# A two-layer transformer step on one core: the bias rows and weights of its front, and the order of additions and lower halves in its last layer

## The chip, the core and the metric

The kernel runs on one core of a Trainium2 chip. TensorE (PE) multiplies matrices, VectorE (DVE) and ScalarE (ACT) work element by element, GpSimd (POOL) does part of that work, and SyncE (SP) issues transfers, as ACT does at the start. Each engine takes its own instructions in order and waits at semaphores for the others. The metric is the device time of one execution in microseconds; the median of three runs stands for the kernel, and one execution is profiled.

## The reference

A layer norm, then attention and a feed-forward part side by side, added to the input; then the same with other forms of both. Cut to what the change touches:

```python
x = x + attention0(norm(x)) + ffn0(norm(x))     # x: 2 x 1024 x 256, all f32
#   attention0: 16 heads, v = einsum('bpd,hde->bphe', xn, W_V) + b_V
#   ffn0: its weights are looked up, w = lut[idx], 16 values
x = x + attention1(norm(x)) + ffn1(norm(x))
#   ffn1: h = relu(xn @ ternary(w_fc).T) ** 2; y = h @ ternary(w_proj).T
#   attention1: the queries times one gate per column and 4 x 512 rows, out-projected
```

## The kernel before

The 2048 rows lie as 16 tiles of 128 in `acc`. Products in f32 precision are made from halves: `hi` is a value rounded by ACT to the fast product type, `lo` is the rest, value minus `hi`, and each product is hi by hi, hi by lo and lo by hi.

The front (`front_block`) has four x chunks g of four tiles. For each, DVE takes `statistics(g)`, ACT the root (`roots`), DVE `normalise`; PE transposes the chunk into two PSUM banks (`transposes`, 16 of 128x128 for two chunks), ACT rounds them to `xt_hi` (`upper`), DVE makes `xt_lo` (`lower`). The values of 16 heads are made in four quarters q of four heads. For a quarter, the weights `raw_v` are loaded, ACT rounds them to `wv_hi`, POOL makes `wv_lo`; a bias row is loaded with one element from each of 512 places into rows 0 and 32 of `vb_raw`, ACT rounds it and DVE makes its lower half, so that a product with `ones_v` adds it. `values(n)`, n = 16q + t, makes tile t of quarter q with seven products of 128x512 into bank n % 4 of `down`; ACT copies it out to `v_out` and SP stores it.

While the value products run, the looked-up weights are made in twelve pieces m: DVE takes the bits of the index, ACT makes six candidates and POOL two, DVE selects among them. ACT's list has one copy of a value product behind each of the candidates 1 to 5 of a piece, so the two go in step. Then come the gate, up and down products of the feed-forward part, the heads, which the change does not touch, and the last layer (`back_block`).

In the last layer the hidden units are made in 20 pieces n of 128 units by 512 rows, five to a chunk g. PE makes the product (`hidden`), ACT takes `relu(n)`, DVE multiplies the two for the square (`b_h`), ACT rounds it (`hidden_upper`) and POOL makes the lower half (`hidden_lower`). `outputs(n)`, two for each chunk, multiplies halves by the gate and by `w_proj`; `add_output(n)` on DVE adds the result to `acc` in three instructions, and SP stores two tiles. PE's order is hidden 0 to 9, then for g from 0 to 3 the two outputs of chunk g and the burst of five pieces of chunk g + 2. `outputs(n)` waits for `out_done` of n - 2 (its bank) and for all lower halves of its chunk. POOL also adds a row (`add_row`) to each chunk.

DVE's order at the tail, before:

```python
            for n in range(10, NH):
                hidden(n)
                if n >= 2 * HT and n % HT == HT - 1:
                    for k in range(2):
                        add_output(2 * (n // HT - 2) + k)
```

and ACT's: `relu(n + 1)` always ahead of `hidden_upper(n)`, so piece 9 is rounded after the relu of piece 10.

Of the kernel before, what the change touches and what calls it, by code (L numbers as in the profile page):

```python
# [82 lines left out]
def front_block(nc, x, idx, lut, b_o, w_qkv, v_scr, ident_d, acc, xt_hi, xt_lo, ident, load_first_head):  # L83
# [10 lines left out]
    with ExitStack() as ctx:  # L94
# [25 lines left out]
        vb_raw = sb("f_vb_raw", [P, VW])  # L120
        vb = sb("f_vb", [P, 2, VW], F32R)

        with nc.sbuf_tensor("f_raw_v", [P, KT, VW], F32) as raw_v, \
# [19 lines left out]
        vbraw_in = sem("f_vbraw_in")  # L143
# [41 lines left out]

        def candidate(m, j, cols):
# [5 lines left out]
        def _(sp):  # L192
            x_v = x.rearrange("(g t p) d -> g p t d", p=P, t=TG)

            def load_values(q):

                wait(sp, wvlo_done, q)
                for i in range(4):
                    sp.dma_start(raw_v[:, :, i * DH:(i + 1) * DH],
                                 w_qkv[4 * q + i, :, MV:MV + KT * DH].rearrange("p (k n) -> p k n", k=KT)  # L200
                                 ).then_inc(rawv_in, 16)
                wait(sp, vb_done, q)
                sp.wait_ge(zeroed, 1)
# [27 lines left out]
        def _(act):  # L231
            act.dma_start(lut_sb[:, :], lut[0, :].partition_broadcast(P)).then_inc(lut_in, 16)
            act.dma_start(ident[:, :], ident_d).then_inc(ident_in, 16)
            for i, (a, b) in enumerate(((0, WG), (WG, 2 * WG), (2 * WG, WCOLS))):
                act.dma_start(idx_sb[:, a:b], idx[:, a:b]).then_inc(idx_in[i], 16)
# [13 lines left out]
            def value_weights(q):  # L249

                act.wait_ge(rawv_in, 64 * (q + 1))
# [1767 lines left out]
```

## Time and profile before

| | us |
|---|---|
| median of 3 runs (lowest, highest) | 1274.4 (1272.83, 1274.72) |
| the profiled execution | 1277.39 |
| its span, first to last instruction | 1275.7 |

The page gives for each engine the time in which it was busy in the profiled execution. The order of time lists one engine's instructions with start and duration, alike neighbours merged (x8), and in brackets how long the engine was idle ahead of one and what released it. Matmuls overlap in their pipeline, so the step from start to start is what one costs. The granted clock of TensorE is 1.00 at its higher level (2.4 GHz) and 0.50 at its lower (1.2 GHz).

### The profile page before, as it was taken

How to read it: one execution, taken by the hardware profiler on the slowest of the kernel's cores; microseconds unless marked ns; L12 is line 12 of the kernel's file. 1: busy time of each engine (PE TensorE's matmuls, PEld its weight loads, DVE VectorE, ACT ScalarE, POOL GpSimd, SP SyncE). 2: the span in 40 equal slices, each digit the busy share in tenths (PEclk: the TensorE clock that was granted, in tenths of full speed). 3: DMA queues.
4: the chain of work that ended last, by engine and by line, in shares of the span. 5: the costliest groups of instructions: out<-in, count | busy, mean ns of one | idle time of the engine just before them, and what ended most of it. 6: DMA issues, size and time to landing. Idle time of an engine off the chain costs nothing. (4 is left out here: it accounts for less than half of the span.)

```text
span 1275.7 us, 20950 instructions
## 1 busy us (share of the span) xinstructions
PE 1175.7 (92%) x6402; PEld 984.1 (77%) x6402; DVE 969.0 (76%) x2068; ACT 958.7 (75%) x2036; POOL 954.7 (75%) x953
## 2 busy tenths in 40 slices
PE   2899999869999999999999999999999999857976
PEld 2688788657888888888888888888888887645876
DVE  4887322267999999999989999999999997478524
ACT  1778522248999999999999999999999999626411
POOL 1644332369999999999999999999999998325543
PEclk9999999978999999999999999999999999878788
DMA  6355400001011011010110101101101100030001
GB/s 174 124 165 179 144 1 1 29 1 50 15 37 34 17 51 30 22 34 18 50 34 18 50 15 37 34 18 50 30 22 34 34 21 18 1 104 1 1 17 50
DMA packets 62669, 56.35 MB, mean 44 GB/s; under 512 B 7392, under 2 KB 50784, under 8 KB 62560
## 3 DMA queue, kind: packets, MB, share of 16 engines
q1 hardware_dynamic: 61840, 52.75, 13.8%
q10 hardware_dynamic: 720, 2.27, 0.5%
q8 instruction: 54, 0.88, 0.3%
q14 instruction: 55, 0.45, 0.1%
HBM read 36.13 MB, written 18.87 MB: 43 GB/s over the span
## 5 line engine op out<-in xcount | busy, mean ns | idle before, releaser
L947 POOL TENSOR_TENSOR a_g<-a_g,a_e 128x128 f32<-128x128 f32 (+7 forms) x256 | 361.9, 1430 | 5.4 <-ACT a_e L820 2.7
L1007 DVE CUSTOM_DVE_ANT_0 a_e<-a_scores,a_g 128x128 f32<-128x128 f32 (+7 forms) x256 | 189.9, 756 | 27.3 <-issue 13.6
L1036 DVE SCALAR_TENSOR_TENSOR a_rot_b<-a_bank,a_bias,a_sin 64x512 f32<-64x512 f32 x256 | 192.0, 750 | 3.7
L820 ACT ACTIVATE a_e<-a_e,a_nmax 128x128 f32<-128x128 f32 (+7 forms) x256 | 192.3, 778 | 0.0
L829 ACT ACTIVATE a_e<-a_g 128x128 f32<-128x128 f32 (+7 forms) x256 | 176.1, 688 | 13.0 <-POOL a_g L947 13.0
L1158 PE MATMUL a_bank<-ident,a_g 128*128 128x128 f32 x1152 | 170.2, 275 | 10.1 <-POOL a_g L947 4.0
L972 POOL TENSOR_TENSOR a_qk_lo<-a_rot_a,a_qk_hi 128x512 fp32r<-128x512 f32 x128 | 178.9, 1403 | 0.1
L811 ACT ACTIVATE a_g<-a_scores 128x128 f32<-128x128 f32 (+7 forms) x256 | 162.7, 651 | 17.7 <-PE a_scores L79 13.9
L962 POOL TENSOR_TENSOR a_rot_a<-a_rot_a,a_rot_b 128x512 f32<-128x512 f32 x128 | 165.4, 1292 | 11.8 <-DVE a_rot_b L1036 11.6
L1158 PEld LDWEIGHTS a_bank<-ident,a_g 128*128 128x128 f32 x1152 | 136.2, 141 | 24.0 <-POOL a_g L947 8.6
L77 PE MATMUL a_scores<-a_qk_hi 128*128 128x512 f32 (+3 forms) x384 | 144.2, 376 | 6.5 <-DVE a_top L1007 4.4
L79 PE MATMUL a_scores<-a_qk_hi,a_qk_lo 128*128 128x512 f32 (+3 forms) x384 | 132.7, 346 | 0.0
L78 PE MATMUL a_scores<-a_qk_lo,a_qk_hi 128*128 128x512 f32 (+3 forms) x384 | 132.5, 345 | 0.0
L1090 DVE SCALAR_TENSOR_TENSOR acc<-a_bank,a_rec,acc 128x256 f32<-128x256 f32 x256 | 106.3, 478 | 28.2 <-PE a_bank L1201 28.2
L77 PE MATMUL a_bank<-xt_hi,a_w_hi 128*128 128x512 f32 x256 | 108.3, 423 | 7.7 <-DVE a_rot_b L1036 4.1
L1033 DVE SCALAR_TENSOR_TENSOR a_rot_a<-a_bank,a_bias,a_cos 128x512 f32<-128x512 f32 x128 | 95.4, 745 | 13.9 <-PE a_bank L79 9.9
L1050 DVE TENSOR_TENSOR a_wt_lo<-a_bank,a_wt_hi 128x512 fp32r<-128x512 f32 x128 | 87.8, 686 | 21.7 <-ACT a_wt_hi L864 21.7
L79 PE MATMUL a_bank<-xt_hi,a_w_lo 128*128 128x512 f32 x256 | 102.9, 402 | 0.0
L78 PE MATMUL a_bank<-xt_lo,a_w_hi 128*128 128x512 f32 x256 | 102.8, 401 | 0.0
L939 POOL TENSOR_SCALAR_AFFINE_SELECT a_g<-a_g 128x128 f32<-128x128 f32 x256 | 74.8, 296 | 36.5 <-ACT a_g L811 35.2
L841 ACT ACTIVATE a_qk_hi<-a_rot_a 128x512 fp32r<-128x512 f32 x128 | 79.3, 634 | 19.5 <-POOL a_rot_a L962 18.4
L77 PEld LDWEIGHTS a_scores<-a_qk_hi 128*128 128x128 f32 x384 | 73.4, 191 | 13.9 <-POOL a_qk_lo L972 6.6
(220 smaller groups left out, 3091.0 us busy)
## 6 DMA issues: line engine op xcount, KB each, us to landing
v_scr<-f_v_out SPq DMA_DIRECT2D x64, 256.0 KB, 2.4
a_v<-v_scr SPq DMA_DIRECT2D x32, 512.0 KB, 4.1
a_raw<-in_w_qkv SPq DMA_DIRECT2D x16, 385.5 KB, 3.2
acc<-in_x SPq DMA_DIRECT2D x4, 512.0 KB, 8.9
f_raw_v<-in_w_qkv SPq DMA_DIRECT2D x16, 128.0 KB, 3.2
a_raw_o<-in_w_o SPq DMA_DIRECT2D x16, 128.0 KB, 2.0
out<-acc SPq DMA_DIRECT2D x8, 256.0 KB, 2.1
f_idx<-in_idx ACTq DMA_DIRECT2D x2, 688.0 KB, 9.8
```

Of the source, the lines that this page charges most:

```text
L77: pe.matmul(out, whi, xhi, start=(i == 0), stop=False, **flags)
L78: pe.matmul(out, whi, xlo, start=False, stop=False, **flags)
L79: last = pe.matmul(out, wlo, xhi, start=False, stop=(i == n - 1), **flags)
L811: act.activation(g[:, j % 4, 0:(j + 1) * P], scores[j % 2][:, score_columns(j)], ACT.Sign).then_inc(sign_done, 1)
L820: act.activation(r, r, ACT.Exp, bias=nmax[:, w.batch, t:t + 1], scale=1.0).then_inc(exp_done, 1)
L829: act.activation(e[:, t % 4, 0:(t + 1) * P], g[:, t % 4, 0:(t + 1) * P], ACT.Abs, accum_out=den[:, w.batch, t:t + 1]).then_inc(sum_done, 1)
L947: pool.tensor_tensor(a, a, e[:, t % 4, 0:(t + 1) * P], ALU.mult).then_inc(mult_done, 1)
L962: pool.tensor_tensor(rot_a[:, m % 2, :], rot_a[:, m % 2, :], rot_b[:, m % 2, :], ALU.add).then_inc(rotsum_done, 1)
L972: pool.tensor_tensor(qk_lo[:, w.batch, mat, r], rot_a[:, m % 2, :], qk_hi[:, w.batch, mat, r].bitcast(F32), ALU.subtract).then_inc(qklo_do ...
L1007: dve.tensor_tensor_reduce(e[:, j % 4, 0:(j + 1) * P], scores[j % 2][:, score_columns(j)], g[:, j % 4, 0:(j + 1) * P], SCALE, 0.0, ALU.mul ...
L1036: last = dve.scalar_tensor_tensor(out=rot_b[b:b + 64, m % 2, :], in0=ps[a:a + 64, :], scalar=bias[a:a + 64, mat:mat + 1], in1=sin[a:a + 64 ...
L1158: last = pe.transpose(bank[:, (k - a) * P:(k - a + 1) * P], g[:, t % 4, k * P:(k + 1) * P], ident[:, :])
```

## The change

In the front the bias row is no longer loaded by itself. A quarter's weights come with their bias columns in one transfer (the first one on ACT's queue), and PE multiplies each bias column with the identity, which lays it out as a row in PSUM (`bias_row(q)`); ACT and DVE make its halves from there. The bias product is the last of the seven. The x chunks and then the indices are loaded on SP's queue. The transposes of a chunk stand behind the second product of the chunk before, and ACT's list mixes roots, copies and roundings anew: six copies stand ahead of the candidates.

In the last layer DVE makes the lower halves of odd pieces and adds the rows, the output additions of a chunk stand ahead of the burst, and ACT rounds the last piece of a burst ahead of the next relu.

```diff
             def load_values(q):
                 wait(sp, wvlo_done, q)
-                for i in range(4):
-                    sp.dma_start(raw_v[:, :, i * DH:(i + 1) * DH],
-                                 w_qkv[4 * q + i, :, MV:MV + KT * DH].rearrange("p (k n) -> p k n", k=KT)
-                                 ).then_inc(rawv_in, 16)
-                wait(sp, vb_done, q)
-                sp.wait_ge(zeroed, 1)
-                for row in (0, 32):
-                    sp.dma_start(vb_raw[row:row + 1, :], w_qkv[4 * q:4 * q + 4, :, MV + KT * DH + 2]
-                                 .rearrange("h n -> (h n)").unsqueeze(0),
-                                 allow_slow_non_contiguous=True).then_inc(vbraw_in, 16)
-            sp.dma_start(acc[:, 0:TG, :], x_v[0]).then_inc(x_in[0], 16)
-            sp.dma_start(acc[:, TG:2 * TG, :], x_v[1]).then_inc(x_in[1], 16)
-            load_values(0)
-            for g in range(2, G):
+                sp.wait_ge(brow_done, q)
+                sp.dma_start(raw_v[:, :, :], w_qkv[4 * q:4 * q + 4, :, MV:RAW].rearrange("h p c -> p h c")
+                             ).then_inc(rawv_in, 16)
+            for g in range(G):
                 sp.dma_start(acc[:, g * TG:(g + 1) * TG, :], x_v[g]).then_inc(x_in[g], 16)
+            for i, (a, b) in enumerate(((0, WG), (WG, 2 * WG), (2 * WG, WCOLS))):
+                sp.dma_start(idx_sb[:, a:b], idx[:, a:b]).then_inc(idx_in[i], 16)
...
+            act.dma_start(ident[:, :], ident_d).then_inc(ident_in, 16)
+            act.dma_start(raw_v[:, :, :], w_qkv[0:4, :, MV:RAW].rearrange("h p c -> p h c")).then_inc(rawv_in, 16)
             act.dma_start(lut_sb[:, :], lut[0, :].partition_broadcast(P)).then_inc(lut_in, 16)
-            act.dma_start(ident[:, :], ident_d).then_inc(ident_in, 16)
-            for i, (a, b) in enumerate(((0, WG), (WG, 2 * WG), (2 * WG, WCOLS))):
-                act.dma_start(idx_sb[:, a:b], idx[:, a:b]).then_inc(idx_in[i], 16)
...
                     if j:
-                        if done % T == 4 and done // T + 1 < NG:
-                            value_weights(done // T + 1)
+                        if done in (8, 22, 38):
+                            value_weights((8, 22, 38).index(done) + 1)
+                        if done in (9, 25, 41):
+                            value_bias((9, 25, 41).index(done) + 1)
+                        if done == NV:
+                            continue
                         values(done)
...
-                pe.matmul(o, ones_v[:, :], vb[:, q % 2, :], start=True, stop=False)
                 for kt in range(KT):
...
+                if t == 0:
+                    pe.wait_ge(vb_done, q + 1)
+                pe.matmul(o, ones_v[:, :], vb[:, q % 2, :], start=False, stop=True).then_inc(val_done, 1)
+            def bias_rows(q):
+                pe.wait_ge(rawv_in, 16 * (q + 1))
+                if q:
+                    pe.wait_ge(xt_lo_done, KT * (G - 1 if q == 1 else G))
+                for i in range(4):
+                    last = pe.matmul(bias_row(q)[:, i * DH:(i + 1) * DH], raw_v[:, i, KT * DH + 2:KT * DH + 3],
+                                     ident[:, :], start=True, stop=True)
+                last.then_inc(brow_done, 1)
             pe.wait_ge(ident_in, 16)
             transposes(0)
-            transposes(1)
+            bias_rows(0)
             pe.wait_ge(ones_done, 2)
             for g in range(G):
-                if g == 1:
-                    transposes(2)
-                    transposes(3)
                 pe.wait_ge(xt_lo_done, KT * (g + 1))
                 for t in range(g * TG, (g + 1) * TG):
                     values(t)
+                    if t == g * TG + 1 and g + 1 < G:
+                        transposes(g + 1)
+                    if t == T - 8:
+                        bias_rows(1)
...
             for n in range(NH):
-                if n + 1 < NH:
+                burst_ends = n >= 2 * HT - 1 and n % HT == HT - 1
+                if n + 1 < NH and not burst_ends:
                     relu(n + 1)
                 hidden_upper(n)
+                if n + 1 < NH and burst_ends:
+                    relu(n + 1)
...
-            for n in range(NH):
+            for n in range(0, NH, 2):
                 hidden_lower(n)
-                if n >= 8 and n % 2 == 0 and (n - 8) // 2 < G:
-                    add_row((n - 8) // 2)
...
             hidden(9)
+            hidden_lower(9)
             gate_lower(1)
-            for n in range(10, NH):
-                hidden(n)
-                if n >= 2 * HT and n % HT == HT - 1:
-                    for k in range(2):
-                        add_output(2 * (n // HT - 2) + k)
+            for g in range(G):
+                add_row(g)
+            for g in range(2, G):
+                add_output(2 * g - 4)
+                add_output(2 * g - 3)
+                for n in range(HT * g, HT * (g + 1)):
+                    hidden(n)
+                    if n % 2 == 0 and n > HT * g:
+                        hidden_lower(n - 1)
+                if HT * (g + 1) % 2 == 0:
+                    hidden_lower(HT * (g + 1) - 1)
```

The lower halves of pieces 1, 3, 5 and 7 are likewise put between DVE's other work, that of piece 1 between `hidden(2)` and `differences(1)`.

TensorE's list at the start of the front, before: the transposes of two chunks (into the banks f_gate and f_up), and then the seven products of value tile 0, the bias product (f_vb) first.

```order
L501 MATMUL f_gate<-ident,f_xn 128x128 x8
L501 MATMUL f_up<-ident,f_xn 128x128 x8
L515 MATMUL f_down<-f_vb,f_ones_v 128x512
L517 MATMUL f_down<-f_wv_hi,xt_hi 128x512
L518 MATMUL f_down<-f_wv_lo,xt_hi 128x512
L519 MATMUL f_down<-f_wv_hi,xt_lo 128x512
```

After the change:

```order
L522 MATMUL f_gate<-ident,f_xn 128x128 x8
L551 MATMUL f_down<-ident,f_raw_v 1x128 x4
L538 MATMUL f_down<-f_wv_hi,xt_hi 128x512
L539 MATMUL f_down<-f_wv_lo,xt_hi 128x512
L540 MATMUL f_down<-f_wv_hi,xt_lo 128x512
L538 MATMUL f_down<-f_wv_hi,xt_hi 128x512
```

One chunk is transposed, four bias products follow, and the value products start; the second chunk's transposes now stand behind two value tiles.

ACT's list in the same place, before: the roots (f_std), the weights' and the bias row's rounding, the copies of the transposed chunks, and the first candidate (f_chosen).

```order
L239 ACTIVATE f_std<-f_veps 128x4 x3
L254 ACTIVATE f_wv_hi<-f_raw_v 128x1024
L256 ACTIVATE f_vb<-f_vb_raw 128x512
L246 ACTIVATE xt_hi<-f_gate 128x512 x2
L239 ACTIVATE f_std<-f_veps 128x4
L246 ACTIVATE xt_hi<-f_up 128x512 x2
L246 ACTIVATE xt_hi<-f_gate 128x512 x2
L246 ACTIVATE xt_hi<-f_up 128x512 x2
L276 ACTIVATE f_chosen<-f_bit,f_lut,f_dlut 128x344
```

After the change:

```order
L234 ACTIVATE f_std<-f_veps 128x4
L249 ACTIVATE f_wv_hi<-f_raw_v 128x1024
L234 ACTIVATE f_std<-f_veps 128x4
L241 ACTIVATE xt_hi<-f_gate 128x512 x2
L260 ACTIVATE f_vb<-f_down 1x512
L234 ACTIVATE f_std<-f_veps 128x4
L241 ACTIVATE xt_hi<-f_up 128x512 x2
L267 ACTIVATE f_v_out<-f_down 128x512 x2
L234 ACTIVATE f_std<-f_veps 128x4
L241 ACTIVATE xt_hi<-f_gate 128x512 x2
L267 ACTIVATE f_v_out<-f_down 128x512 x4
L241 ACTIVATE xt_hi<-f_up 128x512 x2
```

The weights moved ahead of the second root, and six copies of value tiles (f_v_out) moved between the chunks' copies.

DVE's list in the last layer, from the second gate's column (b_w_a) on, before: pieces 7 to 9 (b_h), the gate's lower half, the burst of five, and then the first chunk's output additions.

```order
L1665 TENSOR_SCALAR b_w_a<-b_w_out,b_a_col 128x256 x2
L1682 TENSOR_TENSOR b_h<-b_bank,b_r 128x512 x3
L1670 TENSOR_TENSOR b_c_row<-b_bank,b_b_out 128x256
L1673 TENSOR_TENSOR b_g_lo<-b_bank,b_g_hi 128x512
L1682 TENSOR_TENSOR b_h<-b_bank,b_r 128x512 x5
L1689 SCALAR_TENSOR_TENSOR acc<-b_bank,b_scale,acc 128x256 x2
L1695 SCALAR_TENSOR_TENSOR acc<-b_bank,b_wprod,acc 128x512
```

After the change:

```order
L1696 TENSOR_SCALAR b_w_a<-b_w_out,b_a_col 128x256 x2
L1715 TENSOR_TENSOR b_h<-b_bank,b_r 128x512 x2
L1720 TENSOR_TENSOR b_ht_lo<-b_h,b_ht_hi 128x512
L1715 TENSOR_TENSOR b_h<-b_bank,b_r 128x512
L1720 TENSOR_TENSOR b_ht_lo<-b_h,b_ht_hi 128x512
L1701 TENSOR_TENSOR b_c_row<-b_bank,b_b_out 128x256
L1704 TENSOR_TENSOR b_g_lo<-b_bank,b_g_hi 128x512
L1727 TENSOR_TENSOR acc<-acc,b_c_row 128x1024 x4
L1735 SCALAR_TENSOR_TENSOR acc<-b_bank,b_scale,acc 128x256 x2
L1741 SCALAR_TENSOR_TENSOR acc<-b_bank,b_wprod,acc 128x512
L1735 SCALAR_TENSOR_TENSOR acc<-b_bank,b_scale,acc 128x256 x2
L1741 SCALAR_TENSOR_TENSOR acc<-b_bank,b_wprod,acc 128x512
```

The lower half of piece 9 stands ahead of the gate's row and lower half, and the rows and output additions ahead of the burst.

## Rows read from the trace of the kernel before

**Rows 1.** The profile page: busy time of each engine, its share, instructions.

```profile
PE 1175.7 (92%) x6402; PEld 984.1 (77%) x6402; DVE 969.0 (76%) x2068; ACT 958.7 (75%) x2036; POOL 954.7 (75%) x953
```

**Rows 2.** TensorE in order of time, front: start, duration, line, tile, [idle before].

```profile
11.05 1.94 PE L501 MATMUL f_gate<-ident,f_xn 128*128 128x128 f32 x8 [11.05 <-DVE f_xn L403]
27.54 0.77 PE L515 MATMUL f_down<-f_vb,f_ones_v 128*128 128x512 f32 x1 [10.81 <-DVE f_vb L418]
33.16 0.39 PE L519 MATMUL f_down<-f_wv_hi,xt_lo 128*128 128x512 f32 x1
36.59 1.03 PE L501 MATMUL f_gate<-ident,f_xn 128*128 128x128 f32 x8
37.46 1.04 PE L501 MATMUL f_up<-ident,f_xn 128*128 128x128 f32 x8
41.43 0.47 PE L515 MATMUL f_down<-f_vb,f_ones_v 128*128 128x512 f32 x1 [2.93 <-DVE xt_lo L411]
63.91 0.76 PE L515 MATMUL f_down<-f_vb,f_ones_v 128*128 128x512 f32 x1 [2.78 <-issue]
67.03 0.47 PE L515 MATMUL f_down<-f_vb,f_ones_v 128*128 128x512 f32 x1
```

**Rows 3.** ACT in order of time, front, same columns.

```profile
23.32 1.04 ACT L254 ACTIVATE f_wv_hi<-f_raw_v 128x1024 fp32r<-128x1024 f32 x1
39.57 0.67 ACT L276 ACTIVATE f_chosen<-f_bit,f_lut,f_dlut 128x344 f32<-128x344 int32 x1 [0.28 <-DVE f_bit L432]
143.60 0.60 ACT L263 ACTIVATE f_v_out<-f_down 128x512 f32<-128x512 f32 x1 [1.04 <-PE f_down L519]
```

**Rows 4.** DVE in order of time, front.

```profile
21.15 1.41 DVE L387 BATCH_NORM_STATS2 f_stats<-acc 128x6 f32<-128x256 f32 x4 [6.45 <-DMA acc<-in_x]
25.39 1.29 DVE L411 TENSOR_TENSOR xt_lo<-f_gate,xt_hi 128x512 fp32r<-128x512 f32 x2 [2.22 <-ACT xt_hi L246]
26.71 0.68 DVE L418 TENSOR_TENSOR f_vb<-f_vb_raw,f_vb 1x512 fp32r<-1x512 f32 x1
```

**Rows 5.** POOL in order of time, front.

```profile
24.44 2.35 POOL L341 TENSOR_TENSOR f_wv_lo<-f_raw_v,f_wv_hi 128x1024 fp32r<-128x1024 f32 x1 [22.59 <-ACT f_wv_hi L254]
```

**Rows 6.** TensorE in order of time, last layer.

```profile
1214.73 0.36 PE L77 MATMUL b_bank<-b_g_hi,xt_hi 128*128 128x256 f32 x1 [1.50 <-DVE b_g_lo L1673]
1222.43 0.39 PE L1844 MATMUL b_bank<-xt_hi,b_w_ter 128*128 128x512 f32 x1
1233.32 0.55 PE L77 MATMUL b_bank<-b_g_hi,xt_hi 128*128 128x256 f32 x1 [6.08 <-DVE acc L1695]
1253.98 0.55 PE L77 MATMUL b_bank<-b_g_hi,xt_hi 128*128 128x256 f32 x1 [6.07 <-POOL b_ht_lo L1514]
```

**Rows 7.** DVE in order of time, last layer.

```profile
1213.89 0.69 DVE L1673 TENSOR_TENSOR b_g_lo<-b_bank,b_g_hi 128x512 fp32r<-128x512 f32 x1 [0.20 <-ACT b_g_hi L1450]
1271.46 0.88 DVE L1689 SCALAR_TENSOR_TENSOR acc<-b_bank,b_scale,acc 128x256 f32<-128x256 f32 x2 [2.14 <-PE b_bank L1868]
```

**Rows 8.** Windows, last layer: stretch, its length, busy time of each engine, clock, DMA.

```profile
1233.30:1238.00 4.70, 4.68 (x22) 4.70 (x23) 1.41 (x3) 0.00 (x0) 2.30 (x2) 0.50 0.35 115
1238.00:1243.10 5.10, 5.10 (x45) 5.10 (x45) 0.00 (x0) 0.00 (x0) 0.00 (x0) 1.00 0.00 0
```

**Rows 9.** One line's instructions: L1765, durations in ns min/median/max.

```profile
L1765 PE MATMUL b_bank<-b_w_in,b_beta_bc x4: 1061/1061/1221, 1131.5 to 1134.2; 128*128 128x512 f32 x4
```

**Rows 10.** One line's instructions: L450, same columns.

```profile
L450 DVE TENSOR_TENSOR acc<-acc,f_down x4: 1220/1220/1222, 170.7 to 246.7; 128x1024 f32<-128x1024 f32 x4
```

**Rows 11.** One line's instructions: L1514.

```profile
L1514 POOL TENSOR_TENSOR b_ht_lo<-b_h,b_ht_hi x20: 1254/1276/2864, 1189.8 to 1253.9; 128x512 fp32r<-128x512 f32 x20
```

**Rows 12.** ACT in order of time, last layer.

```profile
1213.26 0.60 ACT L1450 ACTIVATE b_g_hi<-b_bank 128x512 fp32r<-128x512 f32 x1 [1.63 <-PE b_bank L1829]
1224.04 0.62 ACT L1468 ACTIVATE b_ht_hi<-b_h 128x512 fp32r<-128x512 f32 x1
```

**Rows 13.** One line's instructions: L1630.

```profile
L1630 DVE TENSOR_TENSOR b_kv<-b_kv x2: 2281/2798/3314, 1172.0 to 1189.9; 128x2048 f32<-128x2048 f32 x2
```

More of the change, by code:

```diff
@@ L184, in front_block, with bias_row @@
         ACT_CANDS = 6
+        def bias_row(q):
+            return down[0:1, 3, :] if q == 0 else xtb[q - 1][0:1, :]
         def candidate(m, j, cols):
@@ L294, in hidden @@
                 act.activation(ht_hi[0:m, i, :], h32[0:m, i % 2, :], ACT.Copy).then_inc(hhi_done, 1)
-            for g in range(3):
-                roots(g)
+            roots(0)
             value_weights(0)
+            roots(1)
             upper(0)
-            roots(3)
-            for g in range(1, G):
-                upper(g)
-            done = 0
+            value_bias(0)
+            roots(2)
+            upper(1)
+            values(0)
+            values(1)
+            roots(3)
+            upper(2)
+            for n in range(2, 6):
+                values(n)
+            upper(3)
+            done = 6
             act.wait_ge(dlut_done, 1)
@@ L354, in _ @@
             pool.tensor_scalar(ones_v[:, :], bo[:, 0:P], 0.0, 1.0, ALU.mult, ALU.add).then_inc(ones_done, 1)
+            pool.wait_ge(zeroed, 1)
+            for i in range(2):
+                pool.tensor_scalar(vb[:, i, :], zeros[:, :], 1.0, 0.0, ALU.mult, ALU.add).then_inc(zeroed, 1)
             value_weights(0)
@@ L452, in _ @@
             statistics(0)
-            for g in range(G):
-                if g == 2:
-                    value_bias(0)
+            normalise(0)
+            statistics(1)
+            lower(0)
+            value_bias(0)
+            normalise(1)
+            for g in range(2, G):
+                statistics(g)
+                lower(g - 1)
                 normalise(g)
-                if g + 1 < G:
-                    statistics(g + 1)
-                if g:
-                    lower(g - 1)
             dve.wait_ge(lut_in, 16)
@@ L1677, in hidden @@
                 dve.wait_ge(fc_done, n + 1)
-                if n >= 3:
-                    dve.wait_ge(hl_done, n - 2)
+                if n >= 3 and n % 2:
+                    dve.wait_ge(hle_done, (n - 3) // 2 + 1)
+                elif n >= 3:
+                    dve.wait_ge(hlo_done, (n - 4) // 2 + 1)
                 f = bank[n % 4][:, :]
@@ L1682, in hidden, with hidden_lower, add_row @@
                 dve.tensor_tensor(h32[:, n % 3, :], f, r32[:, n % 2, :], ALU.mult).then_inc(h_done, 1)
+            def hidden_lower(n):
+                dve.wait_ge(hh_done, n + 1)
+                g = n // HT % 2
+                dve.tensor_tensor(ht_lo[g][:, n % HT, :], h32[:, n % 3, :],
+                                  ht_hi[g][:, n % HT, :].bitcast(F32), ALU.subtract).then_inc(hlo_done, 1)
+            def add_row(g):
+                t = acc[:, chunk(g), :]
+                dve.wait_ge(res_done, G)
+                dve.wait_ge(crow_done, g // 2 + 1)
+                dve.tensor_tensor(t, t, c_row[:, g // 2, :].unsqueeze(1).to_broadcast([P, TG, D]),
+                                  ALU.add).then_inc(cadd_done, 1)
             def add_output(n):
@@ L1730, in _ @@
             hidden(4)
+            hidden_lower(3)
             hidden(5)
```

59 lines of the change are left out of this document (35 added, 24 removed).

## The prediction

> **What bounds the kernel now.** I began with the page's busy times: TensorE is busy in 92% of the span [rows 1], so a gain has to come out of the remaining 8% or out of stretches at its lower clock. The diff touches two stages, the front (0 to about 144 us, the value products) and the tail of the last layer (from about 1176 us). I read TensorE's order of time in each; a bracket behind a row is the idle time ahead of it.
>
> In the front the first value product starts at 27.54 us, after 10.81 us of idle put down to the bias row on DVE [rows 2]. Two more idles follow: 2.93 us at 41.43 for xt_lo, and 2.78 us at 63.91, where by the program the second quarter's bias row is waited for. The first 13 matmuls after 27.54 take until 33.16, 0.43 us each, and seven from 63.91 until 67.03 take 0.45: the low clock. From 67.03 (product 17) to the last copy out at 143.60 [rows 3] there are 47 products in about 76.5 us, 1.625 us each, with no idle. So the 64 products make up the stage: 27.54 + 64 x 1.625 (104.0) + 2.6 and 1.5 lost at the low clock (13 x 0.2, 7 x 0.21) + 1.9 for 16 transposes after product 3 + 2.93 + 2.78 = 143.3, against 143.5 observed.
>
> Why 27.54? ACT rounds the weights only at 23.32 [rows 3], since its list has the root of x's third quarter ahead of them, and DVE's statistics of that quarter wait for its transfer until 21.15 [rows 4]. POOL's low half starts at 24.44 and takes 2.35 us [rows 5], and the bias row ends at 27.4 [rows 4].
>
> In the tail, outputs(0) starts at 1214.73, the burst hidden(10) to (14) at 1222.43, outputs(2) at 1233.32 after 6.08 us of idle, outputs(4) at 1253.98 after 6.07 [rows 6]; the last addition starts at 1271.46 [rows 7]. Two outputs take 7.70 us, so one 3.85; a burst takes 1233.32 - 6.08 - 1222.43 = 4.8, some 0.1 of it the tail of its last matmul. Eight outputs and two bursts are 30.8 + 9.4 = 40.2 us; the stretch has 56.7. The other 16.5 us are the two idles (12.15) and the low clock behind each: 22 matmuls in 4.68 us where the high clock does 45 in 5.10 [rows 8], 2.2 us twice. The first idle ends with an addition that DVE's list has behind the whole next burst; the second with POOL's lower halves.
>
> **The front after the change.** The weights go as one transfer on ACT's queue from the start, the x chunks in one row on SP's, and ACT rounds the weights behind the first root alone. The first transposes run from 11.05 for 1.94 us, as now [rows 2]; two copies at 0.6 (an estimate from the 0.60 of the copy at 143.60 [rows 3]) and one lower half at 0.65 (half of the pair's 1.29 [rows 4]) give 14.9 for the first product. The weights make that if they land before 11.4: 1.04 on ACT and 2.35 on POOL are their path [rows 3, 5]. The bias row now is the seventh matmul and is needed 2.6 us later; it is four one-row products and 0.61 + 0.68 behind them, so hidden.
>
> From there: products 0 and 1 at the low clock to 20.9, eight transposes 1.0 (16 took 1.9 above), products 2 to 5 until 28.4, eight transposes until 29.4. Product 6 needs the copy of product 2, which ACT's list has behind two copies of these transposes: 30.4, an idle of 1.0. Products 6 to 9 to 36.9; four bias matmuls 1.1; eight transposes to 39.0. Product 10 needs the copy of product 6, now behind two more copies, two candidates (0.67 [rows 3], 0.6 spaced) and its own: 41.5, an idle of 2.5. Then ACT and TensorE go in step as now. The bias matmul has no row of its kind: 128 columns in f32 are between 0.13 (a transpose, 1.03 for 8 [rows 2]) and 0.55 (half of the 1061 ns of a 512-column f32 product [rows 9]); a quarter of that row, 0.27, has the same columns and kind, so I take it: four are 1.1, three sets on the path 3.3 (1.6 to 6.6). The second to fourth bias rows are asked for before the quarter's end, so the 2.78 goes. SP no longer issues element transfers, and its stores wait for the same copies as before.
>
> Sum: 14.9 + 104.0 + 2.6 + 3.0 (transposes) + 3.3 + 3.5 (ACT's two idles) = 131.3. Gain 143.5 - 131.3 = 12.2 us. The gate stage waits for the last stores and the last weight pieces, which are paced by the same products and move with them.
>
> **The tail after the change.** DVE adds the four rows ahead (4 x 1.22 at the price of a like 128x1024 addition [rows 10]) while TensorE runs outputs(0) and (1), 7.7 us; without that cover they would cost 4.9. The first two output additions come before the burst, so outputs(2) finds its bank free. Odd lower halves go from POOL (1276 ns) to DVE (0.69, as the g_lo row [rows 7, 11]). ACT rounds piece 9 before it waits for relu(10). So both idles and both low stretches should go: -16.5.
>
> Against that, three costs. First, DVE's lower(9) now stands ahead of the gate's lower half, and it waits for ACT's rounding of piece 9, behind the gate's upper half: 1213.26 + 0.60, then 0.5 to 0.6 [rows 12], 0.69 lower(9), 0.42 for the row, 0.69 for g_lo: 1216.2, where g_lo now ends at 1214.58 [rows 7]: +1.6. Second, lower(1) stands ahead of the difference products that gate column_gate(1). Bounds: -0.4 (the large DVE product loses its 1.03 of stretching beside POOL, 3314 against 2281 [rows 13], and 0.69 comes in) to +1.2 (0.69 and half a microsecond of waiting for POOL). POOL still has lower(0) beside that product and lower(2) behind it, so nearer the upper: +0.5. Third, TensorE's idle ahead of outputs(0) grows from 1.50 to 3.1. The clock held after 2.93 us of idle and fell after 2.78 [rows 2], so this is open between 0 and 2.2: +1.0. Net 16.5 - 3.1 = 13.4.
>
> The Trainium skill (SBUF — State Buffer, "SBUF: two separate sides") says that VectorE with two SBUF inputs and GpSimd reading SBUF hold a shared port pair exclusively, one blocking the other for a whole instruction. The stretched product agrees with it; it speaks against splitting the lower halves, and by it the sum would lose 4.8 us if rival 3 below comes about, nothing otherwise.
>
> **Sum.** 12.2 + 13.4 = 25.6. The profiled execution took 1277.4 us (span 1275.7), the median is 1274.4. Its own time becomes 1251.8 (span 1250.1); carried to the median, 1248.8.
>
> **Rivals.**
> 1. The first product is hardly earlier, the change's front part not doing what it is read to do: the one transfer lands late. For it: 21.15 for the third chunk shows how late a queued transfer can land [rows 4]. Against: it is now second on its queue. At 21.15, 1.04 and 2.35 give 24.6, 9.7 later: 1258.5.
> 2. The candidate chain paces the front. ACT's first candidate is at 39.57 now and about 40 after, so the twelve pieces do not start earlier; between 39.57 and 143.60 they took 8.7 us each [rows 3]. Kept at 8.7, 58 products at five to a piece end at 40 + 11.6 x 8.7 = 140.9: 9.6 lost, 1258.4. Against: 8.1 of the 8.7 is five products, so TensorE sets that pace now.
> 3. The lower halves exclude each other and an idle stays in the tail. In the last burst DVE's eight pieces at 0.69 and POOL's two at 1.28 in a row are 8.1, with 1.6 of addition ahead and some 2 of chain 11.7, against 12.4 us of TensorE's own work (4.7 + 7.7). At POOL's longest, 2.86 [rows 11], they are 14.9: 2.6 idle and 2.2 of low clock, 1253.6.
> 4. Slower: the clock. With its short idles in the first 40 us TensorE may stay low. A product at the low clock costs 1.4 more; from 18 further ones on the gain is gone, and at 30 it is 1291. For it: low after both longer idles. Against: it rose within 6 us of work each time [rows 2].
>
> **Chances.** Forecast 0.66; rival 1 0.08; 2 0.08; 3 0.10; 4 0.02; 0.06 for a larger gain. The range: downwards ACT's idles absent (-3.5), the bias matmuls at 0.13 (-1.7), the clock held (-1.0), the middle at its lower bound (-0.9): 1241.7. Upwards it takes in rival 3 and half-sized forms of the first two: 1257; whole, these two and the fourth stay out, 0.18. A measurement here can tell about 0.2%, 2.5 us, from no change. All cases but the fourth are faster by more: 0.97, with 0.01 for same and 0.02 for slower.
>
> **What would show it.** First value product near 15 us; two idles of 1 to 3 us before 42; none at the second quarter; the last value copy near 131.5. In the tail, outputs(0) starting some 3 us after the last bias product of the gate, and no idle over 1 us from there to the last output, the whole stretch near 40 us. Wrong would be a first product past 20, idles on v_out behind product 12, or an idle ahead of outputs(4) or (6).

## The result and the profile after

| | before, us | after, us |
|---|---|---|
| median (lowest, highest) | 1274.56 (1272.83, 1277.46), 4 runs | 1253.26 (1251.14, 1255.46), 4 runs |
| the profiled execution (span) | 1277.39 (1275.7) | 1251.14 (1249.4) |

The ratio is 0.9831, 95% interval 0.9804 to 0.9858: 21.5 us of 1274.56 (18 to 25). The forecast was 1248.8, with a range of 1241.7 to 1257.

The page's row answers to [rows 1], with the two stages shorter and TensorE's share up by two points:

```profile
PE 1173.8 (94%) x6434; PEld 981.8 (79%) x6434; DVE 975.6 (78%) x2082; ACT 959.2 (77%) x2036; POOL 932.1 (75%) x941
```

TensorE in order of time in the changed kernel's front, which answers to [rows 2]. The first row is the transposes, the second the bias products with the identity (four of them, recorded as eight):

```profile
9.49 1.94 PE L522 MATMUL f_gate<-ident,f_xn 128*128 128x128 f32 x8 [9.49 <-DVE f_xn L423]
11.36 1.68 PE L551 MATMUL f_down<-ident,f_raw_v 128*1 128x128 f32 x8
14.73 0.47 PE L538 MATMUL f_down<-f_wv_hi,xt_hi 128*128 128x512 f32 x1 [1.69 <-issue]
15.04 0.39 PE L539 MATMUL f_down<-f_wv_lo,xt_hi 128*128 128x512 f32 x1
...
27.70 0.51 PE L538 MATMUL f_down<-f_wv_hi,xt_hi 128*128 128x512 f32 x1 [1.23 <-ACT f_v_out L267]
...
32.75 1.03 PE L551 MATMUL f_gate<-ident,f_raw_v 128*1 128x128 f32 x8
33.71 0.50 PE L538 MATMUL f_down<-f_wv_hi,xt_hi 128*128 128x512 f32 x1
...
38.81 0.50 PE L538 MATMUL f_down<-f_wv_hi,xt_hi 128*128 128x512 f32 x1 [2.34 <-ACT f_v_out L267]
...
40.11 0.63 PE L540 MATMUL f_down<-f_wv_hi,xt_lo 128*128 128x512 f32 x1
```

The first product starts at 14.73 instead of 27.54, the two idles are those that the prediction named, and the second quarter has none. A set of bias products takes 33.71 - 32.75 = 0.96 us. A product's matmul takes 0.23 us from start to start from 15.04 on, which is the high clock, and 0.43 behind the second idle, the low one, until 43.1.

ACT where front and gate stage meet, the answer to the last line of [rows 3]:

```profile
130.32 0.60 ACT L267 ACTIVATE f_v_out<-f_down 128x512 f32<-128x512 f32 x1 [0.42 <-PE f_down L543]
130.82 1.29 ACT L280 ACTIVATE f_cand<-f_bit,f_lut,f_dlut 128x384 f32<-128x384 int32 x2
132.01 0.51 ACT L331 ACTIVATE f_w_hi<-f_chosen 128x384 fp32r<-128x384 f32 x1
135.94 0.52 ACT L335 ACTIVATE f_w_hi<-f_chosen 128x384 fp32r<-128x384 f32 x1 [3.41 <-DVE f_chosen L505]
136.47 1.28 ACT L294 ACT_TABLE_LOAD   x1
```

The last value copy is at 130.32 instead of 143.60, 13.3 us earlier. But the last weight piece is now chosen after it: ACT waits 3.41 us for DVE's choice. Before, that rounding (at 140.42) stood ahead of the last copies. The table load that opens the gate stage is 6.15 us behind the last copy, where it was 4.34 (143.60 to 147.94), and then TensorE waits longer for the first hidden pieces:

```profile
139.14 0.78 PE L77 MATMUL f_gate<-xt_hi,f_w_hi 128*115 128x512 f32 x1 [3.31 <-DVE f_h L463]
```

The same places in the kernel before, on ACT and on TensorE:

```profile
140.42 0.53 ACT L320 ACTIVATE f_w_hi<-f_chosen 128x384 fp32r<-128x384 f32 x1 [2.31 <-DVE f_chosen L484]
147.94 1.28 ACT L290 ACT_TABLE_LOAD   x1 [3.74 <-DMA v_scr<-f_v_out]
150.61 0.49 PE L77 MATMUL f_gate<-xt_hi,f_w_hi 128*115 128x512 f32 x1 [1.51 <-DVE f_h L443]
```

TensorE's idle was 1.51 us before. The heads (their first product) start at 240.31 instead of 250.28: of 13.3 us, 10.0 are left.

The tail, DVE first and then TensorE, the answers to [rows 6, 7]:

```profile
1203.31 0.69 DVE L1720 TENSOR_TENSOR b_ht_lo<-b_h,b_ht_hi 128x512 fp32r<-128x512 f32 x1 [3.44 <-ACT b_ht_hi L1505]
1203.92 0.42 DVE L1701 TENSOR_TENSOR b_c_row<-b_bank,b_b_out 128x256 f32<-128x256 f32 x1
1204.25 0.68 DVE L1704 TENSOR_TENSOR b_g_lo<-b_bank,b_g_hi 128x512 fp32r<-128x512 f32 x1
1204.85 4.62 DVE L1727 TENSOR_TENSOR acc<-acc,b_c_row 128x1024 f32<-128x1024 f32 x4
...
1245.16 0.88 DVE L1735 SCALAR_TENSOR_TENSOR acc<-b_bank,b_scale,acc 128x256 f32<-128x256 f32 x2 [2.15 <-PE b_bank L1926]
```

```profile
1184.97 5.21 PE L1864 MATMUL b_bank<-b_inv,b_kv 128*128 128x1 f32 x32 [1.54 <-DVE b_inv L1681]
...
1205.08 0.36 PE L77 MATMUL b_bank<-b_g_hi,xt_hi 128*128 128x256 f32 x1 [2.96 <-DVE b_g_lo L1704]
```

From 1205.08 on there is no idle row, and the last addition starts at 1245.16: 40.1 us where there were 56.7. One window over that stretch, the answer to [rows 8] (length, busy time of PE, PEld, DVE, ACT, POOL, then granted clock, DMA share, GB/s):

```profile
1205.00:1246.00 41.00, 40.04 (x296) 38.06 (x296) 26.52 (x42) 11.03 (x20) 6.48 (x5) 1.00 0.14 46
```

The clock was 1.00 throughout in this execution, though 2.96 us of idle stand ahead of it.

### The profile page after: what moved, and what is told of

It is laid out like the page before. It is cut to its first block and busy times, and to the rows that moved or that the text cites. A ratio compares the mean times of both kernels' runs of the same rounds, so it can differ in the third digit from the quotient of the medians.

```text
span 1249.4 us, 21007 instructions
## 1 busy us (share of the span) xinstructions
PE 1173.8 (94%) x6434; PEld 981.8 (79%) x6434; DVE 975.6 (78%) x2082; ACT 959.2 (77%) x2036; POOL 932.1 (75%) x941
## 5 line engine op out<-in xcount | busy, mean ns | idle before, releaser
L1126 DVE SCALAR_TENSOR_TENSOR acc<-a_bank,a_rec,acc 128x256 f32<-128x256 f32 x256 | 106.5, 478 | 28.4 <-PE a_bank L1237 28.4
L77 PE MATMUL a_bank<-xt_hi,a_w_hi 128*128 128x512 f32 x256 | 108.5, 424 | 7.8 <-DVE a_rot_b L1072 4.2
```

The source lines that it names most:

```text
L77: pe.matmul(out, whi, xhi, start=(i == 0), stop=False, **flags)
```

## The experiments

Runs of before on the same chip stand beside each; a gain in us is taken from the ratio and the median of before there. "The change" is the changed kernel.

**One half of the change at a time.** The first kernel has the change's front and the tail of before, the second the front of before and the change's tail. Cut to the lines that tell them apart, against the change:

```diff
 # e1_front_only
-            for n in range(0, NH, 2):
+            for n in range(NH):
                 hidden_lower(n)
...
-            for g in range(2, G):
-                add_output(2 * g - 4)
-                add_output(2 * g - 3)
...
+            for n in range(10, NH):
+                hidden(n)
+                if n >= 2 * HT and n % HT == HT - 1:
+                    for k in range(2):
+                        add_output(2 * (n // HT - 2) + k)
 # e2_tail_only
-                if t == 0:
-                    pe.wait_ge(vb_done, q + 1)
-                pe.matmul(o, ones_v[:, :], vb[:, q % 2, :], start=False, stop=True).then_inc(val_done, 1)
+                pe.matmul(o, ones_v[:, :], vb[:, q % 2, :], start=True, stop=False)
...
```

> The front as changed, the last layer as before. Theory A (the front brings the last value product 13.3 us forward, but the gate stage behind it gives back 3.3 us, an idle of 3.3 instead of 1.5 and low-clock products behind it, so about 10 us reach the end): ratio 0.992, 1264.5 us. Rival B (the whole 13.3 us reach the end, and what the total lacks is lost in the last layer): ratio 0.9895, 1261.2 us. In the trace A has the first head product near 240.3 us and the first output product 9 to 11 us before 1214.7, apart from what the heads vary from run to run; B has it 13 us before.

> The front as before, the last layer as changed. Theory A (the stretch from the first output product to the last addition falls from 56.7 to 40.1 us, the stretch ahead of it grows by about 3.5): 13.1 us, ratio 0.9897, 1261.4 us, and the two parts add up to the whole change. Rival B (the last layer is worth only about 8 us): ratio 0.9937, 1266.5 us.

Front alone: 1268.4 us (1264.18 to 1270.44, 10 runs) beside 1273.11, ratio 0.9954 [0.9934, 0.9974], 5.9 us. Tail alone: 1260.51 (1255.63 to 1261.9, 6 runs), ratio 0.9886 [0.986, 0.9912], 14.5 us. Together they are 20.4 us, so the two halves add up to the change. The tail gave what was expected; the front gave less than either theory of e1 said (10 or 13) and about half of the 12.2 of the prediction. The trace of the second kernel, whose front is that of before, shows why. DVE and TensorE in order of time there, around the second quarter:

```profile
56.05 0.53 DVE L484 COPY_PREDICATED f_cand<-f_bit,f_cand 128x344 f32<-128x344 int32 x1
...
60.58 0.68 DVE L418 TENSOR_TENSOR f_vb<-f_vb_raw,f_vb 1x512 fp32r<-1x512 f32 x1
```

```profile
61.47 0.40 PE L515 MATMUL f_down<-f_vb,f_ones_v 128*128 128x512 f32 x1
```

and the same place on DVE in the kernel before:

```profile
57.46 2.75 DVE L484 COPY_PREDICATED f_cand<-f_bit,f_cand 128x344 f32<-128x344 int32 x1
60.34 0.55 DVE L484 COPY_PREDICATED f_chosen<-f_bit,f_cand 128x344 f32<-128x344 int32 x1
61.03 1.83 DVE L432 TENSOR_SCALAR f_bit<-f_idx 128x344 int32<-128x344 int32 x4
62.88 0.92 DVE L418 TENSOR_TENSOR f_vb<-f_vb_raw,f_vb 1x512 fp32r<-1x512 f32 x1
```

The bias row of the second quarter is ready at 61.26 in one execution, 0.2 us before its product, and at 63.80 in the other, where the product waits until 63.91 [rows 2]. The same program then has the last value copy at 138.49 instead of 143.60, and the heads at 245.12 instead of 250.28. The prediction's profile of before was one of the long executions. Twelve of the 20 runs of before beside these kernels lie between 1271.4 and 1274.3 us, eight between 1277.0 and 1281.1, none between.

**Is it that bias row?** The kernel before with one line changed. The change makes the same edit, on a line that the diff above leaves out:

```diff
 # e8_bias_earlier, against the kernel before
-                if m in (2, 5, 8):
+                if m in (1, 4, 7):
                     value_bias(m // 3 + 1)
```

> The kernel before with one number changed: DVE subtracts the bias row of quarters 2 to 4 one weight piece earlier in its list (pieces 1, 4, 7 for 2, 5, 8). Its runs so far lie in two groups, about 1272 and about 1277 us; the profiled execution is of the second, with an idle of 2.78 us at the second quarter. Theory A (in some executions a choice on DVE is stretched from 0.55 to 2.75 us beside POOL's bias addition, the bias row behind it comes too late, and the execution is some 5 us longer; so the front's term in the prediction was taken from a long execution): no wait at the second quarter, the head stage starts near 245 us, and the runs keep to the first group, 1270 to 1274, none near 1277. Theory B (the two groups have another cause): runs in both groups as before. If the bias row is what the front of the change wins by, more than 3 us below 1272 would show it.

1271.87 us (1269.34 to 1273.82, 12 runs), ratio 0.9985 [0.9966, 1.0004]; no run over 1273.9, while 5 of the 17 runs of before beside it are over 1275 (to 1279.87). The bias row is ready at 55.65, no wait stands at the second quarter, the last copy is at 139.01, the heads start at 245.59. Theory A holds in the trace. In the runs it agrees, though before's spread is less cleanly parted on this chip. The front of before without the late row is thus some 5 us shorter than the one that was costed, and the change's front gains about 0.3% on that (0.9985 less 0.9954, measured on two chips, with intervals that overlap), some 4 us. By the rows it is 3 to 8: the heads start at 245.12 and 245.59 without the late row, and at 237.53 to 242.00 in the six traces with the front as changed (after, e1, e3, e4, e5, e12).

**What the front gives back.** ACT makes four value copies to a piece instead of five from the fifth piece on, so that the pieces end first:

```diff
 # e6_pieces_sooner
                     if j:
+                        if done == NV or (m >= 4 and j == 5):
+                            continue
...
-                        if done == NV:
-                            continue
```

> The changed kernel with ACT making four value copies instead of five in each weight piece from the fifth on, so that the last weight pieces are chosen before the last value products are out. Theory A (the gate stage gives some 3 us of the front's gain back because the last piece is now chosen 5.6 us after the last value): ACT's wait of 3.41 us for the choice goes, TensorE's idle of 3.31 us ahead of a gate product falls to about 1.5, the head stage starts about 3 us earlier, near 237 us; total 1249 to 1251. Theory B (the chain of choices on DVE runs at its own pace, so it is not finished sooner with fewer copies between): the waits stay, the head stage starts at 240 to 242, total unchanged or up to 2 us more, since copies are left over at the end.

1247.38 us (1245.56 to 1248.05, 4 runs), ratio 0.9803 [0.978, 0.9827]. ACT in order of time in its trace:

```profile
128.12 0.53 ACT L335 ACTIVATE f_w_hi<-f_chosen 128x384 fp32r<-128x384 f32 x1 [3.42 <-DVE f_chosen L505]
...
132.80 0.60 ACT L267 ACTIVATE f_v_out<-f_down 128x512 f32<-128x512 f32 x1 [0.51 <-PE f_down L543]
136.92 1.28 ACT L294 ACT_TABLE_LOAD   x1 [3.53 <-DMA v_scr<-f_v_out]
```

The wait for the choice is there still, but ahead of the last copies, and the stores end last again. The table load is 4.12 us behind the last copy (change: 6.15, before: 4.34), and TensorE's idle at the gate product is 1.28 instead of 3.31. From the last copy to the heads are 239.27 - 132.80 = 106.5 us, as in the three traces with the front of before (106.6 to 106.7). In the change's trace it is 110.0, but in e1 and e12, which have the same front, the same 6.15 us to the table load and the same idle of 3.31, it is 108.5. So the order of the pieces gives back 2.0 us, which this edit brings back. The other 1.5 us are the low clock behind the idle of 3.31, which e3, e4 and e5 have too, but e1 and e12 do not. The stretch from 140 to 150 us in the change's trace and in e12 (length, busy time of PE, PEld, DVE, ACT, POOL, then granted clock):

```profile
140.00:150.00 10.00, 10.00 (x39) 7.52 (x39) 2.72 (x4) 3.90 (x7) 4.97 (x4) 0.88 0.00 0
140.00:150.00 10.00, 8.57 (x37) 6.57 (x38) 2.76 (x4) 5.30 (x10) 5.09 (x4) 1.00 0.01 3
```

The heads themselves start only 1.0 us earlier than in the change's trace, since this execution began its products at the low clock (below). The total is below the 1249 to 1251 of theory A; its interval lies under that of the change run again (e12) and overlaps that of the first comparison.

**The second idle.** ACT copies products 6 and 7 ahead of the first candidates:

```diff
 # e7_copies_first
-            done = 6
+            values(6)
+            values(7)
+            done = 8
```

> The changed kernel with ACT's copies of value products 6 and 7 ahead of the first candidates in its list. Theory A (the second idle of TensorE in the front, 2.34 us at product 10, comes from the two candidates and the upper copies that ACT's list has ahead of the copy of product 6): that idle falls below 1.2 us, the low clock behind it (about 1.5 us) goes too, and the last value copy is out 1 to 2.5 us earlier. Theory B (the candidates' delay of about 1.2 us goes through the choices to the gate stage, which is what the front's end waits for): the values end earlier, but the head stage starts no earlier than 240 us, total unchanged.

1252.13 us (1251.02 to 1253.92, 4 runs), ratio 0.9844 [0.9821, 0.9868]: no difference from the change is shown. The idle falls from 2.34 to 1.23 us and the clock holds, but the last copy is only 0.8 us earlier, TensorE's idle at the gate product grows from 3.31 to 4.98, and the heads start at 240.45 (change: 240.31). Theory B: the choices end last, 0.3 us later than before this edit.

**Three parts of the tail.**

```diff
 # e3_lowers_on_pool: all lower halves on POOL
-            for n in range(0, NH, 2):
+            for n in range(NH):
                 hidden_lower(n)
 # e4_additions_behind: a chunk's output additions behind the next burst again
             for g in range(2, G):
-                add_output(2 * g - 4)
-                add_output(2 * g - 3)
                 for n in range(HT * g, HT * (g + 1)):
...
+                add_output(2 * g - 4)
+                add_output(2 * g - 3)
 # e5_gate_lower_first
-            hidden_lower(9)
             gate_lower(1)
+            hidden_lower(9)
```

> The changed kernel with all lower halves of the last layer back on POOL; the rows and the output additions stay on DVE, ahead of the burst, and ACT's order stays. Theory A (the additions ahead are what removes both idles; a burst of five lower halves at 1.28 us fits into the 12 us that TensorE works meanwhile): no idle over 1 us ahead of outputs(2), (4) or (6), and outputs(0) starts 1 to 2 us earlier, since DVE's list no longer holds lower(9) ahead of the gate's lower half: 1251 to 1253 us. Rival (the split is needed): an idle of 2 to 4 us ahead of outputs(4) or (6) and low-clock products behind it: 1256 to 1259 us.

> The changed kernel with each chunk's two output additions back behind the burst on DVE; the split lower halves and ACT's order stay. Theory A: outputs(2) and outputs(4) wait again for the bank, 4 to 6 us each with 2 us of low clock behind, the stretch from the first output product to the last addition 52 to 56 us instead of 40.1: 1265 to 1269 us. Rival (the split of the lower halves and the early rounding of piece 9 had removed the idles): the stretch stays under 44 us, 1253 to 1257 us.

> The changed kernel with DVE's lower(9) behind the gate's lower half instead of ahead of it. Theory A (the prediction's first cost in the tail: lower(9) waits for ACT's rounding and holds g_lo up): g_lo ends about 1.4 us earlier, TensorE's idle ahead of outputs(0) falls from 2.96 to about 1.5 us, and the section from column_gate(1) to outputs(0) from 20.1 to about 18.6; total about 1.5 us less, 1250 to 1253 where the changed kernel has 1253. Theory B (something else, such as the row's product or the weights, releases outputs(0)): the idle stays near 3, total unchanged.

All on POOL: 1252.02 us (1247.83 to 1253.69, 4 runs), ratio 0.982 [0.9789, 0.9851], no idle from outputs(0) on, and the idle ahead of it is 1.50. The split is not needed. Additions behind: 1266.83 (1262.34 to 1269.71, 9 runs), ratio 0.9933 [0.9912, 0.9954]; the idles are back, and the stretch from outputs(0) to the last addition is 54.75 us instead of 40.08, so this order carries 14.7 of the 16.65 us that the stretch lost. ACT's early rounding and the rows on DVE were not undone one by one. TensorE in order of time there:

```profile
1209.00 0.35 PE L77 MATMUL b_bank<-b_g_hi,xt_hi 128*128 128x256 f32 x1 [2.95 <-DVE b_g_lo L1704]
...
1225.53 0.55 PE L77 MATMUL b_bank<-b_g_hi,xt_hi 128*128 128x256 f32 x1 [4.03 <-DVE acc L1741]
...
1245.65 0.55 PE L77 MATMUL b_bank<-b_g_hi,xt_hi 128*128 128x256 f32 x1 [5.13 <-DVE acc L1741]
```

Gate's half first: 1248.72 (1246.77 to 1250.7, 4 runs), ratio 0.9816 [0.9792, 0.9841], and TensorE's row ahead of outputs(0) in its trace:

```profile
1204.63 0.36 PE L77 MATMUL b_bank<-b_g_hi,xt_hi 128*128 128x256 f32 x1 [1.50 <-DVE b_g_lo L1704]
```

2.96 fell to 1.50: lower(9) costs 1.46 us there, as theory A said. The section from the column sums' start to outputs(0) fell further than the expected 18.6, to 17.01 from 20.11 (taken up below). The total's interval overlaps that of the change, so the total alone does not show it.

**Together, and one port.** The three edits of e3, e6 and e7 in one kernel; the same with POOL kept from its first subtraction until DVE's second variances are done; the same three with e5's order in place of e3's; and the change again on the same chip:

```diff
 # e10_combined_port, against e9_combined
+            pool.wait_ge(var_done, 2)
             value_weights(0)
```

> The changed kernel with three edits together: all lower halves of the tail on POOL, four value copies to a piece from the fifth piece on, copies of products 6 and 7 ahead of the candidates. Theory A (the gate stage's give-back of 3.5 us, DVE's wait for the rounding of 1.5 us and the idle at product 10 with its low clock are separate losses on the chain): they add, head stage near 236 to 238 us, outputs(0) some 46 us after the last layer's first product, total 1245 to 1247, 6 to 8 below the changed kernel on the same chip. Theory B (the losses hide one another or the clock takes them back): no better than the kernel with the pieces sooner alone, 1247 to 1249.

> The same three edits, and POOL starts the value weights' low half only when DVE's second set of variances is done. Theory A (the small variance addition on DVE, 128x4, takes 1.5 us instead of 0.2 because POOL's subtraction from 10.4 us keeps it off until it ends): the addition takes 0.2 us, the first value product starts 0.8 to 1.3 us earlier, near 13.7, bounded by the low half that then ends about 13.6; head stage and total about 1 us less than with the three edits alone. Theory B (the addition is slow for another reason, or the first product waits for the weights then): addition stays above 1 us, or first product not before 14.5; total unchanged.

> The three edits, but the lower halves of the tail left on two engines as in the change, with only lower(9) moved behind the gate's lower half. Theory A (with lower(9) out of the way, two engines or POOL alone make no difference, since no lower half is waited for in the tail): within 1.5 us of the three edits with all on POOL. Theory B (the split shortens the bursts): 2 us or more below it. Theory C (DVE's halves stand in the way of the column-gate stage too): 1.5 to 3 us above it.

> The changed kernel once more, on the same chip as the three combinations. Theory A (the front of the change has no execution-to-execution jump of 5 us, the second quarter's bias row being asked for early): runs within 1250 to 1257 with no gap between two groups, last value copy at 129 to 133 us, a head stage at 238 to 242. The variance addition again 1.4 to 1.6 us, ACT's wait for the last choice again 3.4, TensorE's idle ahead of outputs(0) again near 3. Theory B: two groups about 5 us apart as in the kernel before.

| kernel | median, us | lowest to highest | ratio to before, interval | heads start |
|---|---|---|---|---|
| e9_combined | 1247.52 | 1247.39 to 1249.1 | 0.9822 [0.9799, 0.9845] | 237.41 |
| e10_combined_port | 1247.57 | 1243.77 to 1249.12 | 0.981 [0.9784, 0.9836] | 238.96 |
| e11_combined_split | 1248.89 | 1246.43 to 1249.48 | 0.9826 [0.9799, 0.985] | 237.54 |
| e12_change_again | 1254.55 | 1250.79 to 1257.33 | 0.9874 [0.9849, 0.9898] | 241.1 |

Before was 1271.61 here (9 runs, none over 1274.4), so the change gains 16 us by its ratio (17.1 between the medians) where the first comparison said 21.5. That fits a before with no long execution among its runs, where the first comparison had one in four (1277.46); the two intervals overlap. The combination is 7.0 us faster than the change on the same chip, but half a microsecond above the 1245 to 1247 that adding losses gave; against the kernel with the pieces sooner alone (0.9803) nothing more is shown. So theory B of e9 is not excluded. Lower halves on POOL alone or on two engines made no difference beyond the scatter (e11, 1.4 us, theory A). The port edit did what it was for, on DVE, POOL and TensorE in e10's trace:

```profile
11.24 0.17 DVE L417 TENSOR_SCALAR f_veps<-f_mv 128x4 f32<-128x4 f32 x1
```

```profile
11.49 2.17 POOL L358 TENSOR_TENSOR f_wv_lo<-f_raw_v,f_wv_hi 128x1024 fp32r<-128x1024 f32 x1 [8.47 <-DVE f_veps L417]
```

```profile
13.81 0.77 PE L541 MATMUL f_down<-f_wv_hi,xt_hi 128*128 128x512 f32 x1 [0.91 <-POOL f_wv_lo L358]
```

The addition takes 0.17 us, as theory A said; the product starts 0.6 us earlier than in e9 (14.44), short of the 0.8 to 1.3 expected, since it now waits for POOL's later subtraction; and the total does not change. e12 has no two groups 5 us apart, and its addition (1.49 us), its wait for the last choice (3.41) and its idle ahead of outputs(0) (2.96) are those of the change's first trace.

## Why the prediction was right, and where it was wrong

**Right:** faster, and inside the range, by steps that the traces bear out. From profiled execution to profiled execution the sum was off by 0.7 us (26.3 of span for 25.6), and that closeness is luck, since larger errors cancelled:

| part of the span | before, us | after, us | gain | forecast |
|---|---|---|---|---|
| start to the last value copy | 143.60 | 130.32 | 13.3 | 12.2 |
| last copy to the heads' first product | 106.68 | 109.99 | -3.3 | 0 |
| heads, to the last layer's first transposes (not changed) | 876.99 | 875.02 | 2.0 | 0 |
| from there to outputs(0) | 87.46 | 89.75 | -2.3 | -2.1 |
| outputs(0) to the last addition | 56.73 | 40.08 | 16.65 | 15.5 |

The first product was forecast for 14.9 and came at 14.73. Two things in it cancelled: the transposes began 1.56 us earlier than costed (9.49 for 11.05), and DVE's variance addition took 1.47 us beside POOL's subtraction instead of 0.17, which held back the root that ACT has ahead of the first roundings. The two idles were forecast at 1.0 and 2.5 and measured 1.23 and 2.34; the second quarter's is gone; the last copy was forecast for 131.5 and came at 130.32. Bias products cost 0.96 a set, not 1.1. In the tail both idles and both low stretches went, the 16.5 us of the sum; the split of the lower halves did no harm, so rival 3 did not come, and neither did the others: the weights made it, the candidates did not pace the values, and the clock was not lost for long. The front's moves were not run one at a time, apart from the earlier bias row (e8): which of them brings the first product forward is read from rows alone.

**Wrong, first: the size of the front's gain, carried to the median.** The sum took its 2.78 us of idle and 1.5 of low clock at the second quarter from one execution and spoke of "its own time", then moved all 25.6 us onto the median. That idle is met in some executions only: the bias row came at 63.80 in one and at 61.26 in another, for a product due at 61.1 to 61.5. The long executions are some 5 us longer (last copy at 143.60, against 138.49 and 139.01 in e2 and e8). Without these 5 the sum is 20.6.

**Wrong, second: "The gate stage waits for the last stores and the last weight pieces, which are paced by the same products and move with them."** The stores moved, the pieces did not move as far: with six copies ahead of the candidates, the copies run out before the pieces do. The table load is 1.8 us later behind the last copy (6.15 for 4.34), and TensorE's longer idle (3.31 for 1.51) is the same delay seen on another engine. The other 1.5 of the 3.3 us are the low clock behind that idle, which e1 and e12 did not have. The prediction had this under rival 2, as a chain that paces the whole front; it ended last only at the front's end. 20.6 less 1.8 to 3.3 is 17.3 to 18.8. The last comparison gives 16 (13 to 19 by its interval); the 21.5 of the first has a long execution of before among its four runs.

**A size off: the way to outputs(0).** Net cost 3.1 was said, 1.6 for lower(9), 0.5 for lower(1), 1.0 for the clock behind. Lower(9) costs 1.46 (e5). Lower(1) costs 0.1: from the start of DVE's large product (b_kv) to the reciprocal ahead of the column sums are 7.55 us before and 7.67 after, since lower(1) takes 0.60 and the difference behind it falls from 1.17 to 0.68. The large product keeps its stretching (3.31 and 3.33). The clock behind the idle held in the change's trace, but it was low for longer ahead of it: from the column sums' start to outputs(0) are 20.11 us, of which 1.46 is lower(9) and 1.65 the rest over the 17.0 of before. In the change run again it is the other way round: 16.89 there, with the same idle of 2.96, and then 1.5 us lost behind it (granted clock 0.78 over the first 7.8 us; 41.59 us to the last addition instead of 40.08). From the column sums' start to the last addition are 58.5 (e6, e12) or 60.2 us (after, e2, e7) with lower(9) ahead, and 55.5 to 55.6 (e3, e10) or 57.1 (e5, e9, e11) without. If the shorter forms belong together and the longer ones too, lower(9) ahead costs about 3 us, half of it at the low clock on one side of the idle or the other; what picks the form no run shows.

**A term in the wrong place: the low clock of the first two products, 2.6 us.** In the profiled execution they ran at the high clock; in e4, e6, e10, e11 and e12 the first 7 to 13 of their 14 matmuls ran at the low one (0.43 us a matmul). The 1.6 us that were lost instead stand behind the second idle. With both idles as in the change, e1 lost nothing at either place and e6 4.2 us at the two together, so the term belongs to an execution: 0 to 4 for the 2.6.

## What to carry to other kernels

Before a wait is counted as gain, see whether it is in every execution: where a row is ready within 0.2 us of its use, one profile shows either a wait or none, and a second trace of the same stage can settle it. When a stage gets shorter, list all that the next one waits for and move each along its own chain; here one loop count (four copies instead of five) brought back the 2 us that the first version lost, and the low clock behind them where it came. A wait and the idle that it causes on the next engine are one loss and are counted once. An addition that frees a bank belongs ahead of the burst that covers it, which is where 14.7 of the 16.65 us of the tail's stretch lie.

## What was not expected of the hardware

DVE and POOL kept each other off. The addition of 128x4 took 0.17 us before and between 1.42 and 1.62 in the ten executions in which POOL's 2.17 us subtraction had begun ahead of it, and 0.17 again when POOL came second (e10). A choice of 128x344 took 0.53 us, or 2.75 beside POOL's addition of 128x1024. The Trainium skill (SBUF — State Buffer, "SBUF: two separate sides") calls the shared port pair an exclusive lock, held for a whole instruction by whichever began first, also against a DVE operation in a 2-port perf mode. These rows agree with it: in the change's trace the addition ends with POOL's subtraction, at 12.6.

```profile
11.11 1.47 DVE L414 TENSOR_SCALAR f_veps<-f_mv 128x4 f32<-128x4 f32 x1
10.39 2.17 POOL L356 TENSOR_TENSOR f_wv_lo<-f_raw_v,f_wv_hi 128x1024 fp32r<-128x1024 f32 x1 [7.38 <-ACT f_wv_hi L249]
```

In which mode the addition ran no run here shows. The price was mostly paid by what stood behind the instruction: a root on ACT, a bias row on DVE.

The granted clock of the first value products differed between executions of the same front: high from the second matmul on in six traces, low for 7 to 13 matmuls in five, 1.5 to 2.7 us. Ahead of outputs(0) the same idle of 2.95 or 2.96 us was followed by the high clock in after, e2, e4 and e7 and by the low one in e6 and e12. The heads, untouched, took between 873.9 us (e6) and 878.8 (e4) from their first product to the last layer's first transposes. Totals of this kernel scatter by some 5 us, and an edit worth 1 or 2 is read from its own rows, not from the total.
